# x put into the open output bank by ScalarE, weights rounded on TensorE, three shifts back on GpSimd, and new orders

### What does this kernel compute?

```
xn  = layernorm(x)                          # x: 4 x 1024 x 128, float32
out = x + conv(xn) + ffn(xn)

# conv: a complex decaying filter along the 1024 steps, channel by channel
state[t] = decay * exp(i*theta) * state[t-1] + init * xn[t];   y = real(state) * gate

# ffn: every operand is first rounded to FP4 in blocks of 16
def fp4_quant_dequant(v):
    scale = max(|v|, block) / 6
    return nearest_grid(v / scale) * scale   # 0 .5 1 1.5 2 3 4 6, signed
gate = fp4(xn) @ fp4(w_gate).T               # 128 -> 352
up   = fp4(xn) @ fp4(w_up).T
h    = silu(gate) * up
ffn  = fp4(h) @ fp4(w_down).T                # 352 -> 128
```

### Which lines change?

- ScalarE copies x of a group into `ps_o` (`seed_out`), after TensorE has opened the bank with a product of zeros (`open_out`); TensorE's product of x and the identity is left only for the last three tiles.
- The gate and up weights are divided in two parts; ScalarE makes `big`, and TensorE adds v, plus big and minus big in a PSUM bank, which rounds. The down weights go the same way in place of three passes on GpSimd.
- In pairs 9, 11 and 13 the shift goes to a tile of its own, GpSimd shifts back, and ScalarE makes `big` in two steps (a square, then a sum).
- Six small steps of a series move from GpSimd to ScalarE; groups 2 to 7 of u and 1 to 6 of y are made in one GpSimd instruction in place of two.
- The orders of all four engines are new.

```diff
+        BACK = (9, 11, 13,)
-            def round_down():
-                pool.wait_ge(s_dbig, 1)
-                pool.tensor_tensor(wd_v[:, :], wd_big[:, :], wd_v[:, :], ALU.subtract).then_inc(s_dt, 1)
...
+            def shift_back_late(q):
+                pool.wait_ge(s_ht, done(q))
+                if q >= 3:
+                    pool.wait_ge(s_hq, q - 2)
+                pool.tensor_tensor(hn[q % 3][:, :, :], big[q % 2][:, :, :], ht[n_back(q) % 2][:, :, :],
+                                   ALU.subtract).then_inc(s_hnp, 1)
...
+            def square_h(q):
+                act.wait_ge(s_hv, done(q))
...
+                act.activation(hsq[:, :, :], in_slot(q), ACT.Square, scale=math.sqrt(BEND)).then_inc(s_hsq, 1)
...
+            def seed_out(g):
+                act.wait_ge(s_open, g + 1)
+                n = 1 if g == NG - 1 else TG
+                act.copy(ps_o[:, 0:n * D], flat(x_all[:, g * TG:g * TG + n, :])).then_inc(s_seed, 1)
...
+            def place_w(n):
+                pe.wait_ge(s_wv, n + 1)
+                pe.matmul(w_bank(n), ident[:, :], w_v[:, w_cols(n)], start=True, stop=False)
...
+            def round_w(n):
+                pe.wait_ge(s_signs, 2)
+                pe.wait_ge(s_wbig, n + 1)
+                pe.matmul(w_bank(n), plus[:, :], w_big[:, w_cols(n)], start=False, stop=False)
+                pe.matmul(w_bank(n), minus[:, :], w_big[:, w_cols(n)], start=False, stop=True).then_inc(s_wr, 1)
...
+            def open_out(g):
...
+                pe.matmul(ps_o[:, :], plus[:, :], nil[:, :], start=True, stop=False).then_inc(s_open, 1)
...
-                pe.matmul(o, ident[:, :], x_all[:, t, :], start=True, stop=False)
+                if t >= NT - 3:
+                    pe.matmul(o, ident[:, :], x_all[:, t, :], start=True, stop=False)
...
-            def shift_w():
-                dve.wait_ge(s_wabs, 1)
-                dve.scalar_tensor_tensor(w_v, w_big[:, :], FLOOR, w_v, ALU.max, ALU.subtract).then_inc(s_wstep, 1)
...
+            def scale_down():
+                dve.wait_ge(s_dr, 1)
+                dve.tensor_tensor(blocks(w_q[:, GU:]), blocks(ps_o[:, 0:I]), spread(w_scale[:, GU // BLK:]),
+                                  ALU.mult).then_inc(s_dq, 1)
```

### What did one profiled run look like?

The page is one execution under the profiler, slowest core; times in us unless marked ns, Lnnn a source line. Parts: engine busy times, 40 slices in busy tenths (PEclk is TensorE's granted clock), DMA queues, the critical chain, the costliest instruction groups (busy, mean ns, idle before and its releaser), DMA issues.

```text
span 127.4 us, 2171 instructions
## 1 busy us (share of the span) xinstructions
PE 107.8 (85%) x641; PEld 82.5 (65%) x641; DVE 115.9 (91%) x215; ACT 98.5 (77%) x223; POOL 109.1 (86%) x130
## 2 busy tenths in 40 slices
PE   3601879864859989999999999999999999999992
PEld 3601244333326948697869777877887787879992
DVE  0889999989999999999999999999999999999940
ACT  4869996769998878988997699759966778745642
POOL 4568799999899999999999999999999996956440
PEclk9975699999999999999999999999999999999999
DMA  4992000000000000020002000100200020020202
GB/s 126 259 364 91 0 3 0 0 5 0 0 0 0 5 0 0 0 82 5 0 0 82 3 0 24 66 0 0 82 0 0 0 88 0 0 82 3 88 0 82
DMA packets 2891, 4.90 MB, mean 39 GB/s; under 512 B 448, under 2 KB 832, under 8 KB 2880
## 3 DMA queue, kind: packets, MB, share of 16 engines
q1 hardware_dynamic: 2736, 4.77, 10.9%
q10 hardware_dynamic: 144, 0.00, 0.1%
HBM read 2.67 MB, written 2.10 MB: 37 GB/s over the span
## 4 chain that ended last, share of the span: by engine, by line
DVE 41%; PE 34%; issue 10%; ACT 7%; POOL 3%; DMA 2%; DVEq 0%; ACTq 0%; POOLq 0%
PE ps_u L1088 10%; PE ps_o L1148 7%; DVE hn L1540 7%; DVE ps_u L1500 6%; DVE state L1561 5%; DVE ps_u L1496 5%; DVE ps_u L1526 5%; PE ps_g L1077 5%; PE ps_h L1111 4%; DVE ps_u L1472 3%; DMA par<-params_in 2%; PE ps_o L1137 2%; DVE ps_u L1532 2%; ACT big L766 2%; DVE bn L1365 2%
## 5 line engine op out<-in xcount | busy, mean ns | idle before, releaser
L1077 PE MATMUL ps_g<-wg_T,xq_T 128*128 128x352 f32 x64 | 25.0, 473 | 3.5 <-ACT silu L755 2.7
L482 POOL TENSOR_TENSOR hq<-hn,den 128x704 f32<-128x704 bf16 x15 | 20.8, 1387 | 4.9 <-DVE hn L1540 4.9
L1148 PE MATMUL ps_o<-wd_T,hq_T 128*128 128x128 f32 x174 | 24.2, 275 | 0.0
L1088 PE MATMUL ps_u<-wu_T,xq_T 128*128 128x352 f32 x64 | 23.0, 474 | 1.0 <-DVE hn L1540 0.9
L1148 PEld LDWEIGHTS ps_o<-wd_T,hq_T 128*128 128x128 f32 x174 | 22.3, 193 | 1.4 <-ACT hq_T L761 0.3
L451 POOL TENSOR_TENSOR u<-xn_T,in_tab 128x512 f32<-128x512 f32 x16 | 20.4, 1283 | 0.0
L467 POOL TENSOR_TENSOR y<-state,out_tab 128x512 f32<-128x512 f32 x16 | 20.2, 1277 | 0.1
L755 ACT ACTIVATE silu<-ps_g 128x352 f32<-128x352 f32 x32 | 14.9, 466 | 4.3 <-PE ps_g L1077 4.2
L761 ACT COPY hq_T<-ps_h 128x384 f32<-128x384 f32 x31 | 14.8, 479 | 4.0 <-PE ps_h L1111 3.9
L766 ACT ACTIVATE big<-ps_u 128x704 bf16<-128x704 f32 (+1 forms) x17 | 12.2, 720 | 5.8 <-DVE ps_u L1526 5.4
L1088 PEld LDWEIGHTS ps_u<-wu_T,xq_T 128*128 128x128 f32 x64 | 11.1, 190 | 8.0 <-DVE hn L1540 2.3
(11 more groups left out here) (169 smaller groups left out, 235.8 us busy)
## 6 DMA issues: line engine op xcount, KB each, us to landing
x_all<-x_in SPq DMA_DIRECT2D x8, 256.0 KB, 6.6
out<-x_all SPq DMA_DIRECT2D x7, 256.0 KB, 2.0
w_raw<-w_in SPq DMA_DIRECT2D x1, 560.0 KB, 6.4
out<-x_all SPq DMA_DIRECT2D x1, 128.0 KB, 1.7
out<-x_all SPq DMA_DIRECT2D x2, 64.0 KB, 1.6
par<-params_in ACTq DMA_DIRECT2D x1, 3.5 KB, 2.9
```

Source lines behind the costliest of these rows:

```text
L482: pool.tensor_tensor(hq_blocks(q), hn_blocks(q), pair_scales(den[q % 4]), ALU.mult).then_inc(s_hq, 1)
L1077: pe.matmul(ps_g[:, 0:I], x_cols(t), wg_T[:, :], start=True, stop=True).then_inc(s_gate, 1)
L1088: pe.matmul(slot(q)[:, j, 0:I], x_cols(t), wu_T[:, :], start=True, stop=True).then_inc(s_up, 1)
L1148: m = pe.matmul(place(t), hq_T[t % 3][:, c * P:(c + 1) * P], wd_T[:, c, :], start=False, stop=(c == NCH - 1))
```

### How fast was the old version?

| what | before |
|---|---|
| median of 3 runs | 130.41 us |
| the profiled execution | 129.23 us |
| its span | 127.4 us |
| PE (TensorE matmul) busy | 107.8 us (85%) |
| PEld (weight load, beside PE) busy | 82.5 us (65%) |
| DVE (VectorE) busy | 115.9 us (91%) |
| ACT (ScalarE) busy | 98.5 us (77%) |
| POOL (GpSimd) busy | 109.1 us (86%) |
| chain that ended last | DVE 41%, PE 34%, issue 10%, ACT 7%, POOL 3% |

### Faster or slower?

The kernel now needs 3.3% less time.

| what | before | changed |
|---|---|---|
| median of the timed runs | 131.68 us (4 runs: 130.31, 130.41, 132.94, 222.99) | 125.88 us (4 runs, 125.75 to 126.55) |
| the profiled execution | 129.23 us | 125.79 us |
| its span | 127.4 us | 124.0 us |
| VectorE busy, and the rest of the span | 115.9 + 11.5 us | 112.2 + 11.8 us |
| TensorE / ScalarE / GpSimd busy | 107.8 / 98.5 / 109.1 us | 105.8 / 106.7 / 107.8 us |

The ratio of the times is 0.967, 95% interval 0.961 to 0.973: faster by 3.3%. It is taken over the undisturbed runs, which leaves out the 132.94 and 222.99 us of before and rests on two of its runs, 130.31 and 130.41 us. The kernel before took 130.15, 130.22 and 129.39 us (medians) in the three later sets of runs, so of its medians those are the ones to compare with.

The account below looks back on a forecast made before the run. VectorE's order was taken to set the pace: its net -3.6 us, if all reached the end, would give 126.8 us. About 1 us given back for GpSimd made the forecast 127.7 us, range 125.5 to 130.4.

Parts of the forecast that it names:

- VectorE's account: VectorE loses shifts back (2.6 us) and weight passes (1.9), gains down-weight scaling (0.5) and fixed costs (0.4): net -3.6 us.
- The 1 us given back: Added to the time: GpSimd follows closely, may wait early for the input table, and has longer passes; about 1 us.
- The joined halves: On GpSimd, u and y: joining halves saves some 0.17 us in each of 12 places, 2 us.
- the passes that GpSimd took over: Three shifts back on GpSimd, some 1.55 us each, 4.7 us in all, where it had 4 us free.
- TensorE's relief: TensorE loses 11.4 us of x products, gains 4 to 5 us of openings and weight rounding; room, above all after 90 us.
- The way to the other side: Last third: GpSimd limits, ScalarE's copies and squares delay roundings, each of three pairs costs 1.5 us more than saved: 133.5 us.

### Why was the prediction right, and where a step of it missed?

**The main cause.** VectorE sets the pace, and it was given 3.6 us less to do: busy 112.2 in place of 115.9 us. Its idle time grew by only 0.2 us, and the span fell from 127.4 to 124.0 us. With the gate and up weights rounded on VectorE again (1.6 us of work, early), every pair from the fourth to the last was 1.5 us late and the kernel took 127.7 us in place of 125.9. With the three shifts back on VectorE again it took 129.1 us. The first of these bears on the half of the gain that is there by pair 4, the second on the half that comes after pair 8.

**VectorE's account (right).** The prediction took 3.6 us off VectorE: three shifts back, two passes over the weights, less the down weights and two fixed costs. The profile shows 3.63 us, and 0.51 us for the scaling of the down weights where 0.5 was expected.

**The 1 us given back (missed).** The prediction gave back 1 us because GpSimd would follow closely and wait for the input table, and so forecast 127.7 us. The table cost GpSimd 0.2 us, and VectorE waited 0.3 us for one u of GpSimd; its whole idle time grew by 0.2 us. The worry was not empty: with u and y in halves again (1.6 us more work for GpSimd) the kernel took 127.7 us. The joined halves, which the prediction priced rightly at 0.17 us each (0.18 measured), are part of what pays for the passes that GpSimd took over. The prediction put these passes in the stretch from 105 us on, where GpSimd had 4 us free. Two of the three start before it, at 88.3 and 100.4 us. GpSimd still kept up: it had waited 4.9 us for VectorE's h in the kernel before, and waits 0.3 us at the same place in the changed one.

**The time of the runs (in part luck).** The measured gain is 3.3% where 2.1% was forecast, and 125.88 us lies only 0.4 us inside the range of 125.5 to 130.4. From 130.41 to 125.88 us it is 4.5 us, more than the 3.6 us that VectorE was given and the 3.4 us between the profiled executions. The kernel before runs mostly at 129.1 to 129.4 or at 129.8 to 130.4 us, the changed one three times at 125.8 to 126.0 and once at 126.55 us. Between the lower times and between the higher ones the gain is some 3.5 us. So of the 1.8 us by which the forecast missed, 1 us is the term for GpSimd, and the other 0.8 us is not traced to the change.

**TensorE's relief (size wrong, role missed).** The prediction took 11.4 us off TensorE, the busy time of the x products' group, and put 4 to 5 us back. TensorE's busy time fell by 2.0 us. Both terms were off. What was put back is 9.2 us by the groups of the changed kernel: 3.0 us for the openings, 4.8 for the gate and up weights (the first of them at a granted clock of 0.50, from 12 to 16 us) and 1.4 for the down weights. And a group's time is not what leaves when it goes: with x added by TensorE again and the openings out, the groups differ by 8.2 us (11.2 less 3.0) and TensorE's busy time by 3.9. Groups overlap: those of TensorE in the kernel before add up to 136.7 us, and it was busy 107.8. Yet this small relief mattered: with x on TensorE again the kernel took 128.4 us, and VectorE waited 1.7 us for TensorE. The prediction called it room, not a condition.

**The way to the other side (real, but not here).** It was that in the last third GpSimd and ScalarE get in the way, each of the three pairs costs 1.5 us more than it saves, and the time ends at 133.5 us. The three shifts back alone in the old order went that way, though less far: 132.2 us, 1.8% more than before, with VectorE working 2.0 us less and idling 5.2 us more (0.6 us of that after a drop of the clock at 30 to 34 us), 2.2 us of it for ScalarE's two steps and 1.3 us for GpSimd's u. x put in by ScalarE alone in the old order took 132.0 us.

**What the prediction did not weigh.** The order is part of the change. With four parts undone together in the new order (the three shifts back, the gate and up weights, x, the joined halves) the kernel took 132.2 us, 1.9% more than before. Undone one by one, they cost 3.2, 1.9, 2.6 and 1.8 us, 9.5 us in all, while undone together they cost 6.3 us. None of these numbers is a part's own share of the gain. What is shown is that VectorE's lost work appears as gained time, and that in the new order TensorE's relief and GpSimd's joined halves are needed for that. That the new order is needed is shown for two parts, each at one placing in the old order; all the parts together in the old order were not tried. Nor was what the down weights on TensorE and the six small steps on ScalarE bring.

The Trainium skill bears on one piece. "PSUM — Partial Sum Buffer", section "PSUM: the matmul accumulator", says that writes of VectorE and ScalarE neither set nor clear the bits by which a matmul adds or overwrites, and that only TensorE changes them. By that rule the opening product is what lets the y products add to the x that ScalarE copied in; in this trace it costs 0.38 us for each of eight openings. No run here leaves it out while ScalarE puts x in.

### What carries over to other kernels?

Where one engine sets the pace, write its busy time and its idle time side by side for each kernel: work taken off it counts only as far as the idle time does not grow. A pass moved to engines that are nearly full needs other work laid over its longer hand-over, so a part tried alone in the old order can look like a loss (+1.8%) and belong to a gain (-3.3%). Don't price the removal of overlapping matmuls by the busy time of their group (8.2 us by the groups were 3.9 us of TensorE's busy time here).

### What did the runs show of the hardware that was not expected?

What a drop of TensorE's granted clock costs depends on where it falls. In the changed kernel the clock was 0.50 from 10 to 16 us, with u and y in halves again it was 1.00 there, and the product of pair 0 starts at 21.69 us in both: this drop cost nothing. In the profile of x put in by ScalarE alone in the old order, the clock was 0.58 from 30 to 34 us, so part of that stretch ran at the lower of the two levels, 1.2 GHz:

```profile
30.00:34.00 4.00, 3.11 (x8) 1.93 (x8) 3.97 (x9) 2.99 (x6) 3.49 (x5) 0.58 0.00 0
34.00:38.00 4.00, 2.90 (x10) 1.26 (x9) 3.44 (x5) 3.48 (x8) 3.26 (x4) 0.99 0.00 0
```

In the 12 us from 20 to 32 us TensorE had worked 8.51 us. VectorE then waited 0.6 us for a silu tile, and the product of pair 2 started at 37.06 in place of 36.31 us, the delay not regained. The profiled execution of before had full clock there; of the last 13 timed ones of that kernel, seven lay at 129.1 to 129.4 us with a mean clock of 0.973 and five at 129.8 to 130.3 us with 0.987, so in them the higher mean clock goes with the longer time. The profiled execution of before, 129.23 us at a mean clock of 0.973, had its drop ahead of 16 us; that of the three shifts back alone in the old order, at 0.987, had it from 30 to 34 us. That the place of the drop makes this difference of some 0.8 us in the timed runs is argued, not shown.

In these runs TensorE's busy time ahead of a stretch does not tell whether the clock drops in it. The kernel before worked 8.52 us in the same 12 us and kept full clock. With u and y in halves in the changed kernel TensorE had worked 11.30 us from 20 to 32 us and 6.58 us from 32 to 42 us, and the clock was 0.61 from 42 to 46 us; in the changed kernel it had worked 11.29 and 6.58 us, and the clock was 1.00. "TensorE: Matmul & The Clock Gate" in the Trainium skill, section "Part 1: The HAM clock gate", says that throttled is the default and activity releases it. The start of the changed kernel agrees: TensorE is idle from 8 to 12 us, the clock is 0.50 from 10 to 16 us, and it is 1.00 from 18 us on; with u and y in halves it was 1.00 all through that start.
